# PSUM operands in the softplus chain of dt, weight units formed later, and unread TensorE products in two waits

### Which function is being tuned?

```python
# Mamba2-like block, then an FFN with binarized weight differences; post-norm
proj = einsum('bsd,ed->bse', x, in_proj_w)          # gate, hBC, dt
hBC = silu(causal_conv(hBC, conv_w) + conv_b)       # hs, B, C
A = -exp(A_log)
dt = clip(softplus(dt + dt_bias), DT_MIN, DT_MAX)   # 0, 100
A_cum = cumsum(dt * A)                              # per chunk of 128 tokens
Y = Y_diag(C, B, exp(segsum), hs*dt) + Y_off(C, states, exp(A_cum)) + hs * D
out = groupnorm(Y * silu(gate)) * norm_w @ out_proj_w.T
x = layernorm(x + out)
W_i = mean_w_i + mean(|w_i - mean_w_i|) * sign(w_i - mean_w_i)   # i = 1, 2, 3
x = layernorm(x + (silu(x @ W1.T) * (x @ W3.T)) @ W2.T)
```

### What was edited?

Intermediates of dt's chain (z, u_exp, the logarithm, tanh_t, dt_raw, adt) go to three PSUM banks that are unused at that time, so that each 512-element step of VectorE in the chain reads or writes PSUM. The factor of adt is made negative by one ScalarE instruction; a 128x1 sum on VectorE becomes the bias of an exponential. TensorE waits for the readers of the banks before it writes them. Units are formed in steps from step 69 on, not 64, so 8 of them and not 18 up to the end of the steps; the others follow at their old places, most of them behind x1. TensorE computes products that nothing reads: three of 128x512 before x has landed, two before x1.

```diff
--- before.py
+++ after.py
@@ -74,7 +74,8 @@
 EXP_SLOTS = [FIRST] + [slot(PPG * gi - 1) for gi in range(1, G)]
 F_SLOTS = [i for i in range(FIRST + 1, UNITS) if i + 2 not in EXP_SLOTS][:3 * FU]
 SUM_STEP = F_SLOTS[-1] + 3
-FORM_FIRST = SUM_STEP + 3
+
+FORM_FIRST = max(SUM_STEP + 3, UNITS - 3)
 UNITS_AT = 38
 
 
@@ -112,6 +113,9 @@
     ps_tok, ps_gate, ps_off, ps_diag, ps_out, ps_misc = bank[2:8]
 
     ps_dt = ps_diag
+
+
+    z, adt, u_exp, ps_ln, tanh_t, dt_raw = ps_dt, ps_dt, ps_tok, ps_tok, ps_gate, ps_gate
 
     outacc, ident, mask = sb("outacc", [P, HID]), sb("ident", [P, P]), sb("mask", [P, S])
     w_hi = [sb(f"w_hi{i}", [P, TILE], F32R) for i in range(SPLIT)]
@@ -152,11 +156,11 @@
     w_middle2 = sb("w_middle", [P, MIDDLE - EARLY, FN])
 
 
-    z, ab, u_exp, w1p = (scores_flat[1][:, i * S:(i + 1) * S] for i in range(4))
-    lnw, corr, tanh_t, dtT = (x_tok2[:, i * S:(i + 1) * S] for i in range(4))
-    adt, cumT, dec, wT = (x_tok2[:, i * S:(i + 1) * S] for i in range(4, 8))
+    ab, w1p = (scores_flat[1][:, i * S:(i + 1) * S] for i in range(2))
+    lnw, corr, dtT = (x_tok2[:, i * S:(i + 1) * S] for i in range(3))
+    cumT, dec, wT = (x_tok2[:, i * S:(i + 1) * S] for i in range(4, 7))
     valid_b, one_row = skip[1], y
-    a_exp, a12, f0, f1 = (tiny[:, i:i + 1] for i in range(4))
+    a_exp, a_neg, f0, f1 = (tiny[:, i:i + 1] for i in range(4))
     xs, wdt_raw = scores_flat[0].rearrange("p (k n) -> p k n", k=KD), y_diag
 
 
@@ -182,8 +186,8 @@
     x_hi_done, x_lo_done, const_set, const_done = sems("x_hi_done x_lo_done const_set const_done")
     dt_mm, z_done, ab_done, u_done, tanh_done, a_exp_done, w_done, lost_done, share_done, ln_done, l1p_done, sp_done = sems(
         "dt_mm z_done ab_done u_done tanh_done a_exp_done w_done lost_done share_done ln_done l1p_done sp_done")
-    clip_done, dt_done, adt_done, scan_done, a12_done, dec_done, f_done, wT_done = sems(
-        "clip_done dt_done adt_done scan_done a12_done dec_done f_done wT_done")
+    clip_done, dt_done, adt_done, scan_done, dec_done, f_done, wT_done = sems(
+        "clip_done dt_done adt_done scan_done dec_done f_done wT_done")
     pe_tab, pe_tab2, tab_done, cum_t_done, ecum_done = sems("pe_tab pe_tab2 tab_done cum_t_done ecum_done")
     w_hi_done, w_lo_done = sems("w_hi_done w_lo_done")
     pe_proj, pe_w, pe_tok, pe_cb, pe_pair, pe_gT, pe_out = sems("pe_proj pe_w pe_tok pe_cb pe_pair pe_gT pe_out")
@@ -378,7 +382,6 @@
                 sp.wait_ge(ln_done, 1)
                 sp.wait_ge(lost_done, 1)
                 sp.wait_ge(tanh_done, 1)
-                sp.wait_ge(sp_done, 1)
                 load_cum(1)
             gi = group_at(i, TOK_LAG + 1)
             if gi is not None and gi + 2 < G:
@@ -469,15 +472,18 @@
 
         act.wait_ge(ld_dtp, 16)
         act.wait_ge(dt_mm, 1)
-        nc.scalar.activation(z, ps_dt[:, :], ACT.Identity, bias=dtp[:, 0:1]).then_inc(z_done, 1)
+        nc.scalar.activation(z[:, :], ps_dt[:, :], ACT.Identity, bias=dtp[:, 0:1]).then_inc(z_done, 1)
         act.wait_ge(z_done, 1)
-        nc.scalar.activation(ab, z, ACT.Abs).then_inc(ab_done, 1)
+        nc.scalar.activation(ab, z[:, :], ACT.Abs).then_inc(ab_done, 1)
         act.wait_ge(ab_done, 1)
-        nc.scalar.activation(u_exp, ab, ACT.Exp, scale=-1.0).then_inc(u_done, 1)
-        nc.scalar.activation(tanh_t, ab, ACT.Tanh, scale=0.5).then_inc(tanh_done, 1)
+        nc.scalar.activation(u_exp[:, :], ab, ACT.Exp, scale=-1.0).then_inc(u_done, 1)
+        nc.scalar.activation(tanh_t[:, :], ab, ACT.Tanh, scale=0.5).then_inc(tanh_done, 1)
         nc.scalar.activation(a_exp, dtp[:, 1:2], ACT.Exp).then_inc(a_exp_done, 1)
+        act.wait_ge(a_exp_done, 1)
+        nc.scalar.activation(a_neg, a_exp, ACT.Copy, scale=-1.0).then_inc(a_exp_done, 1)
         act.wait_ge(w_done, 1)
-        nc.scalar.activation(lnw, w1p, ACT.Ln).then_inc(ln_done, 1)
+        act.wait_ge(lost_done, 1)
+        nc.scalar.activation(ps_ln[:, :], w1p, ACT.Ln).then_inc(ln_done, 1)
 
         def decays():
 
@@ -486,8 +492,7 @@
                 end = (c + 1) * CHUNK
                 nc.scalar.activation(dec[:, end - CHUNK:end], cumT[:, end - CHUNK:end], ACT.Exp, scale=-1.0,
                                      bias=cumT[:, end - 1:end]).then_inc(dec_done, 1)
-            act.wait_ge(a12_done, 1)
-            nc.scalar.activation(f0, a12, ACT.Exp).then_inc(f_done, 1)
+            nc.scalar.activation(f0, cumT[:, OWN - CHUNK - 1:OWN - CHUNK], ACT.Exp, bias=cumT[:, OWN - 1:OWN]).then_inc(f_done, 1)
             nc.scalar.activation(f1, cumT[:, OWN - 1:OWN], ACT.Exp).then_inc(f_done, 1)
 
         act.wait_ge(ld_bcp, 16)
@@ -670,35 +675,33 @@
 
 
         dve.wait_ge(u_done, 1)
-        nc.vector.tensor_scalar(w1p, u_exp, 1.0, None, ALU.add).then_inc(w_done, 1)
+        nc.vector.tensor_scalar(w1p, u_exp[:, :], 1.0, None, ALU.add).then_inc(w_done, 1)
         dve.wait_ge(w_done, 1)
-        nc.vector.scalar_tensor_tensor(out=corr, in0=w1p, scalar=1.0, in1=u_exp, op0=ALU.subtract,
+        nc.vector.scalar_tensor_tensor(out=corr, in0=w1p, scalar=1.0, in1=u_exp[:, :], op0=ALU.subtract,
                                        op1=ALU.subtract).then_inc(lost_done, 1)
         dve.wait_ge(lost_done, 1)
         dve.wait_ge(tanh_done, 1)
-        nc.vector.scalar_tensor_tensor(out=corr, in0=tanh_t, scalar=1.0, in1=corr, op0=ALU.add,
+        nc.vector.scalar_tensor_tensor(out=corr, in0=tanh_t[:, :], scalar=1.0, in1=corr, op0=ALU.add,
                                        op1=ALU.mult).then_inc(share_done, 1)
         dve.wait_ge(share_done, 1)
         dve.wait_ge(ln_done, 1)
-        nc.vector.scalar_tensor_tensor(out=lnw, in0=corr, scalar=-0.5, in1=lnw, op0=ALU.mult, op1=ALU.add).then_inc(l1p_done, 1)
+        nc.vector.scalar_tensor_tensor(out=lnw, in0=corr, scalar=-0.5, in1=ps_ln[:, :], op0=ALU.mult, op1=ALU.add).then_inc(l1p_done, 1)
         dve.wait_ge(l1p_done, 1)
-        nc.vector.scalar_tensor_tensor(out=lnw, in0=z, scalar=0.0, in1=lnw, op0=ALU.max, op1=ALU.add).then_inc(sp_done, 1)
+        dve.wait_ge(share_done, 1)
+        nc.vector.scalar_tensor_tensor(out=dt_raw[:, :], in0=z[:, :], scalar=0.0, in1=lnw, op0=ALU.max, op1=ALU.add).then_inc(sp_done, 1)
         dve.wait_ge(sp_done, 1)
         dve.wait_ge(ld_valid, 16)
-        nc.vector.scalar_tensor_tensor(out=lnw, in0=lnw, scalar=DT_MAX, in1=valid_b[:, :], op0=ALU.min,
+        nc.vector.scalar_tensor_tensor(out=dt_raw[:, :], in0=dt_raw[:, :], scalar=DT_MAX, in1=valid_b[:, :], op0=ALU.min,
                                        op1=ALU.mult).then_inc(clip_done, 1)
         dve.wait_ge(clip_done, 1)
-        nc.vector.tensor_scalar(dtT, lnw, DT_MIN, None, ALU.max).then_inc(dt_done, 1)
-        dve.wait_ge(dt_done, 1)
-        dve.wait_ge(a_exp_done, 1)
-        nc.vector.tensor_scalar(adt, dtT, a_exp, -1.0, ALU.mult, ALU.mult).then_inc(adt_done, 1)
+        nc.vector.tensor_scalar(dtT, dt_raw[:, :], DT_MIN, None, ALU.max).then_inc(dt_done, 1)
+        dve.wait_ge(a_exp_done, 2)
+        nc.vector.tensor_scalar(adt[:, :], dt_raw[:, :], DT_MIN, a_neg, ALU.max, ALU.mult).then_inc(adt_done, 1)
         dve.wait_ge(adt_done, 1)
         dve.wait_ge(const_done, 1)
         for c in range(NCH):
             ch = slice(c * CHUNK, (c + 1) * CHUNK)
             nc.vector.tensor_tensor_scan(cumT[:, ch], one_row[:, ch], adt[:, ch], 0.0, ALU.mult, ALU.add).then_inc(scan_done, 1)
-        dve.wait_ge(scan_done, NCH)
-        nc.vector.tensor_tensor(a12, cumT[:, OWN - CHUNK - 1:OWN - CHUNK], cumT[:, OWN - 1:OWN], ALU.add).then_inc(a12_done, 1)
 
         def scale_rows():
 
@@ -929,6 +932,8 @@
             t = SLOT[gi]
             pe.wait_ge(hs_done, t + 1)
             pe.wait_ge(c_done, gi + 1)
+            if gi == 0:
+                pe.wait_ge(l1p_done, 1)
             tok_read(t)
             for c in range(NCH):
                 last = nc.tensor.matmul(ps_tok[:, c * P:(c + 1) * P], conv[t % CONV][:, c * P:(c + 1) * P], cT[gi % 3][:, :],
@@ -947,13 +952,14 @@
 
         def cum_tables():
             pe.wait_ge(dt_done, 1)
+            pe.wait_ge(adt_done, 1)
             pe.wait_ge(scan_done, NCH)
             pe.wait_ge(const_done, 1)
             nc.tensor.transpose(ps_gate[:, 0:H], cumT[:, OWN:S], ident[:, :]).then_inc(pe_tab2, 1)
 
         def scale_table():
             pe.wait_ge(wT_done, PRIOR)
-            pe.wait_ge(z_done, 1)
+            pe.wait_ge(scan_done, NCH)
             for c in range(NCH):
                 rows = wT if c < PRIOR else dtT
                 last = nc.tensor.transpose(ps_dt[:, c * P:(c + 1) * P], rows[:, c * P:(c + 1) * P], ident[:, :])
@@ -1013,6 +1019,13 @@
             nc.tensor.matmul(ps_out_of(j)[:, :], gT[q % 2][:, i * P:(i + 1) * P], wo_raw_at(j), start=j % PPG == 0,
                              stop=j % PPG == PPG - 1).then_inc(pe_out, 1)
 
+
+        def unread(dst, n):
+            for _ in range(n):
+                nc.tensor.matmul(dst[:, :], mask[:, 0:P], mask[:, :], start=True, stop=True)
```

(6 more changed lines are left out.)

### What did one profiled run look like?

How to read it: one execution, slowest core, us unless ns; L and a number is a source line. 1 busy time by engine, 2 the same in 40 slices (tenths; PEclk the granted TensorE clock), 3 DMA queues, 4 the chain that set the end, 5 groups by cost and what they waited for, 6 DMA issues and landing times.

```text
span 517.2 us, 6922 instructions; the slowest of 8 cores (511.1 to 517.2 us)
## 1 busy us (share of the span) xinstructions
PE 478.6 (93%) x2429; PEld 371.7 (72%) x2429; DVE 356.1 (69%) x540; ACT 317.9 (61%) x549; POOL 285.3 (55%) x174
## 2 busy tenths in 40 slices
PE   2959699999999999999999999999999899887995
PEld 1748587878888788888888888788878677653552
DVE  1596849766585757576857686668768999654841
ACT  3837567876966795769676967696759244310110
POOL 1735756894768476758665867576845352201000
PEclk9979799999999999999999999999999999988999
DMA  8456495578399647863997599929741524629100
GB/s 209 138 172 191 124 300 185 178 224 276 126 261 294 201 159 250 263 224 112 256 292 270 206 269 330 315 93 286 246 158 62 132 92 79 215 67 332 41 0 20
DMA packets 35458, 98.87 MB, mean 191 GB/s; under 512 B 3680, under 2 KB 10208, under 8 KB 34272
## 3 DMA queue, kind: packets, MB, share of 16 engines
q1 hardware_dynamic: 35424, 98.43, 61.6%
HBM read 98.08 MB, written 0.33 MB: 190 GB/s over the span
## 4 chain that ended last, share of the span: by engine, by line
PE 71%; DVE 12%; issue 10%; DMA 3%; ACT 3%; POOL 0%; POOLq 0%; SPq 0%; DVEq 0%; ACTq 0%
PE bank L83 14%; PE bank L85 14%; PE bank L84 14%; PE bank L1013 9%; PE bank L981 7%; PE bank L945 5%; PE bank L985 4%; DVE conv L557 3%; DVE w_early L663 3%; DMA attn<-in_xT 2%; DMA w_middle<-in_w_ffn 1%; PE bank L1020 1%; PE bank L1000 1%; PE bank L934 1%; DVE x_tok L597 1%
## 5 line engine op out<-in xcount | busy, mean ns | idle before, releaser
L816 POOL TENSOR_TENSOR w_lo<-w_raw,w_hi 128x1024 fp32r<-128x1024 f32 x72 | 179.7, 2498 | 79.3 <-ACT w_hi L405 79.2
L557 DVE SCALAR_TENSOR_TENSOR conv<-bank,par,conv 128x511 f32<-128x511 f32 (+2 forms) x192 | 143.2, 746 | 9.3 <-ACT conv L410 4.8
L83 PE MATMUL bank<-x_hi,w_hi 128*128 128x512 f32 (+1 forms) x320 | 130.1, 406 | 8.5 <-DVE cT L557 5.4
L85 PE MATMUL bank<-x_hi,w_lo 128*128 128x512 f32 (+1 forms) x320 | 124.3, 389 | 0.0
L84 PE MATMUL bank<-x_lo,w_hi 128*128 128x512 f32 (+1 forms) x320 | 124.2, 388 | 0.0
L597 DVE TENSOR_TENSOR x_tok<-bank,w_tab 128x512 f32<-128x512 f32 x64 | 44.0, 687 | 77.2 <-PE bank L945 77.2
L410 ACT ACTIVATE conv<-bank,par 128x512 f32<-128x512 f32 x64 | 49.5, 773 | 74.0 <-PE bank L85 74.0
L83 PEld LDWEIGHTS bank<-x_hi,w_hi 128*128 128x128 f32 x320 | 62.1, 194 | 20.6 <-DVE cT L557 5.9
L405 ACT ACTIVATE w_hi<-w_raw 128x1024 fp32r<-128x1024 f32 x72 | 75.4, 1047 | 0.6 <-DMA w_raw<-in_w_tiles 0.6
L981 PEld LDWEIGHTS bank<-x_tok,attn 128*128 128x128 f32 x384 | 52.6, 192 | 32.2 <-issue 24.0
L85 PEld LDWEIGHTS bank<-x_hi,w_lo 128*128 128x128 f32 x320 | 61.7, 193 | 12.9
(11 more groups left out here) (125 smaller groups left out, 623.1 us busy)
## 6 DMA issues: line engine op xcount, KB each, us to landing
w_raw<-in_w_tiles SPq DMA_DIRECT2D x72, 512.0 KB, 5.4
f_raw<-in_w_ffn SPq DMA_DIRECT2D x48, 448.0 KB, 6.0
wo_raw<-in_w_out SPq DMA_DIRECT2D x58, 256.0 KB, 5.8
attn<-cum_rows SPq DMA_DIRECT2D x8, 1024.0 KB, 8.5
w_early<-in_w_ffn SPq DMA_DIRECT2D x4, 896.0 KB, 11.0
attn<-in_w_ffn SPq DMA_DIRECT2D x4, 896.0 KB, 14.4
w_middle<-in_w_ffn SPq DMA_DIRECT2D x2, 896.0 KB, 8.6
x_tok<-in_w_ffn SPq DMA_DIRECT2D x2, 896.0 KB, 8.7
```

Source lines behind the costliest of these rows:

```text
L83: nc.tensor.matmul(dst, st_hi, mv_hi, start=first, stop=False)
L85: return nc.tensor.matmul(dst, st_lo, mv_hi, start=False, stop=last)
L557: return nc.vector.scalar_tensor_tensor(out=acc, in0=src[:, lo - d:lo - d + n], scalar=scale, in1=acc, op0=ALU.mult, op1=ALU.add)
L816: nc.gpsimd.tensor_tensor(w_lo[t % SPLIT][:, :], w_raw[t % RAW], w_hi[t % SPLIT][:, :].bitcast(F32), ALU.subtract).then_inc(w_lo_done, 1)
```

### How fast was the old version?

| what | value |
|---|---|
| median of 3 runs | 519.47 us (518.62 to 520.5) |
| profiled execution | 518.89 us, span of its slowest core (core 3) 517.2 us |
| spans of the 8 cores | 511.1 to 517.2 us |
| mean granted TensorE clock of the cores | 0.979 to 0.983 |
| busy: TensorE, VectorE, ScalarE, GpSimd | 478.6 (93%), 356.1 (69%), 317.9 (61%), 285.3 us (55%) |
| longest waits of TensorE | x 9.9 us; cT 5.4; x_tok 5.1 in three; conv 4.2; x1 2.7 |

### Faster or slower?

The edit saved 3.0% of the run time.

The ratio of the changed kernel to the one before is 0.9702, 95% interval 0.9655 to 0.9749: 503.6 us against 519.05 us (the ratio leaves disturbed executions out, so the time is the ratio times the median of before). The profiled execution took 502.88 us. The slowest core's span fell from 517.2 to 501.1 us, and the eight spans are 497.7 to 501.1 us.

The account below looks back on a forecast made before the run. TensorE is busy 93% of the span, so the end moves only by its idling or lower clock. Terms 5 + 2 + 3 + 3 + 1 + 1 = 15 us, cut to 12.5 for later waits: 507 us, range 502 to 513.

Parts of the forecast that it names:

- Contention in dt's chain: Early, two VectorE steps take 2.77 and 2.50 us beside a GpSimd split; one operand in PSUM saves about 4 us.
- The wait for cT: Near the start TensorE waits 5.43 us for cT behind dt's chain; nearly all goes, estimated 5 us.
- Products before x: Near the start, warm products let the dt product end 1.3 us sooner, until ScalarE becomes free.
- The clock after the wait: After the cT wait the clock averages 0.72 over 9 us; keeping it up returns up to 2.5 us, 2 taken.
- Later waits: Data of the first pairs and the exponentials may take some gain back: forecast 12.5 us less, from a sum of 15.
- Forms in the steps: Late, two formed units take 5.20 us in a step beside GpSimd; TensorE idles 4.0 us at 400 to 440; 3 taken.
- The late load: A 3.31 us wait before pairs follows units needing a load issued after the last projection; 3 us, plus 1 of clock.
- The moved units: Ten of eighteen units move behind x1, where VectorE idles 8.26 us; they need 6.1 us and fit.
- Products before x1: Before x1, products fill about 1.7 of 2.7 us of idle time and save perhaps 1 us of low clock.

### Why was the prediction right?

The forecast was 507 us, 12.5 us less; measured were 503.6 us, 15.5 us less, within the range of 502 to 513.

**Main cause.** TensorE had been held up in two places by VectorE, and both are in the main freed. Late, 18 units of FFN weights were formed between the steps. With that alone put back in the changed kernel it took 0.9857 of the time before (0.9789 to 0.9924), 512 us, and the stretch from the 54th pair of heads to x1 took 71.0 to 75.7 us instead of 65.6. This is the larger part, 9.1 us on the slowest core. Early, the softplus chain of dt stood ahead of the taps that TensorE's third step waits for; the stretch from the dt product to the 21st pair fell by 6.6 us on the slowest core and 5.3 in the mean. With one buffer of the chain back in SBUF alone, 4.2 us of the mean returned.

**How near the sum came, and why.** The terms summed to 15 us before 2.5 were taken off. On the slowest core of the two traces the span fell by 16.0 us: 6.6 early where 7 were forecast, 9.1 late where 7 were, 0 at the FFN's start where 1 was, and 0.3 by an earlier x. That the total is so near is in part luck: an undersized term and several oversized ones offset each other.

**Contention in dt's chain: right in mechanism and size.** Two steps of VectorE, the clip of dt from above (times a mask) and its lower bound, had taken 2.77 and 2.50 us while GpSimd split weights, and the forecast took 4 us off for moving one operand of each into PSUM. They now take 0.70 and 0.69 us with a split running: 3.9 us less. With their shared buffer, dt_raw, alone back in SBUF they took 2.46 and 2.50 us again, and cT came late again: TensorE waited 4.0 us for it in the mean of the cores, against 0.9. The Trainium skill says why, in "SBUF — State Buffer", section "Who interferes with whom": a VectorE instruction with at most one SBUF input, outside the two-port modes, does not contend with GpSimd, and one with two SBUF inputs contends with a GpSimd instruction that reads SBUF. The traces agree: the clip has two SBUF inputs in the slow form and one in the fast. The lower bound has one input in either; that it took 2.50 us from SBUF to SBUF and 0.69 from PSUM fits the two-port mode of that section of the Trainium skill, but no run here parted it from other causes.

**The wait for cT: oversized, and gone from the slowest core in part by luck.** The forecast took 5 of 5.4 us off. On five cores 0.8 to 1.8 us of the wait is left, so 3.5 to 4.4 us went. It is 0 on three, the slowest core among them, and just these three ran their first projections at a low clock (0.62 of full speed from 16 to 20 us), so that TensorE came later to the step that needs cT. All four traces with the whole chain in PSUM and the products before x show it: the 10 cores with the low clock waited at most 0.2 us for cT, the 22 with the full clock 0.6 to 1.8 us.

**Products before x: right that they end the dt product sooner, incomplete on what follows.** The forecast had z, the first step of the chain, start 1.3 us sooner; on the slowest core it started at 13.90 and not 15.80 us, 1.6 us sooner after the 0.3 us by which x landed earlier. On six cores the dt product took 3.67 us; on the other two, where TensorE had stood idle 1.9 and 2.1 us between the unread products and x, it took 5.4. What the forecast left out: TensorE, done with dt by 13.2 us, then idles 2.06 us for the low half of the weights, so that its first projection starts only 0.5 us sooner than before (15.29 against 15.77 us), and its granted clock averages 0.62 of 2.4 GHz from 16 to 20 us, where the kernel before had the full clock. So on such a core part of the warm start is paid back in the first projections. With these products alone left out, no core had that low clock, and the first stretch was 1.3 us longer in the mean.

**The clock after the wait: right.** The clock from 33 to 42 us rose from 0.72 to 1.00, worth at most (1.00 - 0.72) x 9 = 2.5 us, of which the forecast took 2. Wait and clock together were forecast at 7 us, and the stretch that holds them fell by 6.6 us on the slowest core.

**Later waits: the step that was oversized.** The forecast summed to 15 us and took 2.5 off for waits that might grow. They grew by 1.4 us: TensorE's wait for the first tokens went from 4.2 to 4.6 us and that for a gate from 0.4 to 1.4 us; the middle stretch of 217.06 us stayed as it was, on every core.

**Forms in the steps: undersized.** The forecast took 3 us for the slow forms (2.6 us each beside a split, 0.6 otherwise). They cost 4.9 us on every core: with 16 units still formed in the steps, none of them of the late load, the stretch took 70.5 and not 65.6 us. The forecast took 3 of the 4.0 us that TensorE idled between 400 and 440 us of the kernel before. Those waits, 2.2 us for the convolution taps and 1.8 for x_tok, went, and a single one of 1.33 us for x_tok is left. About 3.5 of the 4.9 us are such waits; the other 1.4 lie in TensorE's busy time and stay open. How much of the 4.9 us comes from the contention beside the splits, and how much from the place of the units in the queue, no run parted.

**The late load: right in total, not in its parts.** The forecast took 3 us for the wait and 1 us of clock after it. On the slowest core of the kernel before, the two units of the late load cost 74.65 - 70.5 = 4.2 us, forming them included. But TensorE's wait fell from 3.31 to 1.33 us only, by 2.0; the clock after it, 0.63 and 0.52 over 4 us, had been worth about 1.7 us. On four other cores the two units cost 0.6 us, so this term is large only because the time is that of the slowest core.

**The moved units: right.** They were to fit into the 8.26 us in which VectorE waited for the first product. They do: eight of them took 4.85 us and VectorE still waited 2.31 us.

**Products before x1: 1 us forecast, near 0 on the slowest core.** From x1 to the end that core took 47.5 us before and after. On seven cores the stretch fell to 45.8 us from values that were mostly 47.5 to 48.6, and with the products removed alone it was 47.4 us or more on seven cores again. The mechanism holds; the core that set the end missed it in this execution.

### What carries over to other kernels?

Where VectorE runs beside a GpSimd stream that reads SBUF, look for single steps that take three to four times as long as their likes, and give one operand a free PSUM bank; 3.9 us came back from two steps. A PSUM operand is not free: the first step of VectorE in the chain took 0.43 us from SBUF on four cores of the kernel before (0.69 to 0.87 on the others), and takes 0.69 us from PSUM on all eight. Work that is needed only later should not stand in an in-order queue ahead of work that TensorE waits for, and least of all work that depends on a load issued at the last moment: move it to where that engine's own wait is already long. With eight cores, read such a wait on each of them, since the metric pays for the worst (0.6 us on four cores, 4.2 on the one that counted).

### What did the runs show of the hardware?

Filling a wait of TensorE with unread products does not keep the clock for certain. The same two products before x1, at the same place and with the same 1.00 us of waiting left after them, were followed by a full clock on seven cores and by a low one on the eighth; without them one core of eight still kept the full clock through a wait of 2.7 us. Two stretches of core 0 of the changed kernel, at the start of the FFN (columns: stretch, its length, busy time of PE, PEld, DVE, ACT and POOL, granted clock, share of the DMA engines, GB/s):

```profile
455.00:457.00 2.00, 2.00 (x7) 1.00 (x6) 2.00 (x4) 0.44 (x1) 0.00 (x0) 1.00 0.99 272
457.00:459.00 2.00, 2.00 (x7) 0.96 (x6) 2.00 (x4) 0.20 (x1) 0.00 (x0) 1.00 0.91 272
```

and on core 3, whose FFN starts 1.7 us later:

```profile
455.00:457.00 2.00, 2.00 (x4) 1.02 (x5) 2.00 (x4) 0.00 (x0) 0.00 (x0) 0.74 0.86 243
457.00:459.00 2.00, 2.00 (x4) 0.97 (x3) 2.00 (x5) 0.00 (x0) 0.00 (x0) 0.50 0.98 313
```

From x1 to the end the cores took 45.8 to 46.0, 47.4 to 47.6 or 48.4 to 48.8 us in all seven traces, and nothing between.

Nor is a warm start kept for certain. In the five traces with the three products before x, 13 of 40 cores had a clock of 0.72 or 0.73 from 14 to 20 us, behind a wait of 1.8 to 2.6 us for the first low half of the weights; in the two traces without these products, where that wait is 0.5 us at most, all 16 cores had the full clock there.

GpSimd pays too when VectorE contends: two splits took 5.55 us in the kernel before, 5.20 with only the buffer between the two slow steps in SBUF and 4.81 with a PSUM operand in all the chain's steps.
